# Cross attention on one core: spreading the column maxima with four small matmuls instead of diagonals

**Profiler page.** The page is one execution under the profiler, slowest core; times in us unless marked ns, Lnnn a source line. Parts: engine busy times, 40 slices in busy tenths (PEclk is TensorE's granted clock), DMA queues, the critical chain, the costliest instruction groups (busy, mean ns, idle before and its releaser), DMA issues. The chain is left out here.

```text
span 2042.0 us, 26815 instructions
## 1 busy us (share of the span) xinstructions
PE 1979.8 (97%) x9676; PEld 1517.7 (74%) x9676; DVE 1237.8 (61%) x1308; ACT 991.4 (49%) x1077; POOL 742.2 (36%) x329
## 2 busy tenths in 40 slices
PE   8999999889999999999999999998999999999998
PEld 6888888766666666666666666545889999999876
DVE  4322221257777767777777787786746666666555
ACT  4111111156666656666666666653534444545442
POOL 0000000027877777877677786661000000000200
PEclk9999999999999999999999999999999999999999
DMA  7334312400011100211012200014735444444462
GB/s 288 124 124 146 120 62 103 170 34 21 27 67 68 49 27 27 95 55 41 21 47 93 67 9 6 0 57 170 282 125 187 178 178 179 177 180 179 155 231 72
DMA packets 63002, 216.67 MB, mean 106 GB/s; under 512 B 5376, under 2 KB 23296, under 8 KB 55488
## 3 DMA queue, kind: packets, MB, share of 16 engines
q1 hardware_dynamic: 62912, 215.54, 29.6%
HBM read 179.34 MB, written 36.18 MB: 106 GB/s over the span
## 5 line engine op out<-in xcount | busy, mean ns | idle before, releaser
L688 POOL TENSOR_TENSOR xa_sums<-xa_sums,stage 128x1024 f32<-128x1024 f32 x150 | 362.1, 2414 | 80.6 <-ACT stage L632 75.8
L878 PE MATMUL xa_o_ps<-stage,xa_v 128*128 128x512 f32 x768 | 363.8, 597 | 6.9 <-ACT stage L632 6.9
L746 DVE TENSOR_TENSOR xa_peak<-xa_s_ps,xa_peak 128x1024 f32<-128x1024 f32 x224 | 274.2, 1224 | 140.7 <-PE xa_s_ps L113 139.9
L111 PE MATMUL xa_s_ps<-xa_qT_hi,split 128*128 128x512 f32 x544 | 312.4, 574 | 10.1 <-ACT xa_rows L608 4.6
L608 ACT ACTIVATE xa_rows<-xa_s_ps 128x1024 f32<-128x1024 f32 x208 | 213.3, 1026 | 144.6 <-DVE xa_peak L746 114.7
L765 DVE TENSOR_TENSOR xa_rows<-xa_rows,xa_r_ps 128x1024 f32<-128x1024 f32 x208 | 248.4, 1195 | 0.0
L878 PEld LDWEIGHTS xa_o_ps<-stage,xa_v 128*128 128x128 f32 x768 | 144.5, 190 | 130.0 <-issue 110.6
L113 PE MATMUL xa_s_ps<-xa_qT_hi,split 128*128 128x512 f32 x544 | 214.8, 395 | 0.0
L112 PE MATMUL xa_s_ps<-xa_qT_lo,split 128*128 128x512 f32 x544 | 212.4, 391 | 0.0
L688 POOL TENSOR_TENSOR xa_sums<-xa_sums,xa_probs 128x1024 f32<-128x1024 f32 x75 | 179.0, 2386 | 28.1 <-ACT xa_probs L632 24.2
L632 ACT ACTIVATE stage<-xa_rows 128x1024 f32<-128x1024 f32 x144 | 152.2, 1057 | 68.3 <-DVE xa_rows L765 66.4
(11 more groups left out here) (296 smaller groups left out, 4548.9 us busy)
## 6 DMA issues: line engine op xcount, KB each, us to landing
pair_raw<-in_w_qk SPq DMA_DIRECT2D x15, 2048.0 KB, 7.8
pair_raw<-in_w_gv SPq DMA_DIRECT2D x15, 2048.0 KB, 7.7
full<-in_wo SPq DMA_DIRECT2D x16, 1024.0 KB, 5.1
pair_raw<-in_w_out SPq DMA_DIRECT2D x16, 1024.0 KB, 5.0
xa_w_raw<-in_wq SPq DMA_DIRECT2D x15, 1024.0 KB, 5.4
full<-in_ctxT SPq DMA_DIRECT2D x7, 2048.0 KB, 8.4
kT_hi_scratch<-kv_k_hi SPq DMA_DIRECT2D x32, 256.0 KB, 2.1
kT_lo_scratch<-kv_k_lo SPq DMA_DIRECT2D x32, 256.0 KB, 2.1
```

The costliest lines, as they stand in the source:

```text
L111: pe.matmul(out, w_hi, m_hi, start=first, stop=False)
L688: pool.tensor_tensor(sums[:, :, :], sums[:, :, :], probs[j % KEEP], ALU.add).then_inc(added, 1)
L746: dve.tensor_tensor(peak[:, :, :], s_ps[:, 2 * b:2 * b + 2, :], peak[:, :, :], ALU.max).then_inc(peak_done, 1)
L878: last = pe.matmul(o_ps[:, :], v[:, at], probs[j % KEEP][:, t, :], start=j == 0 and t == 0, stop=j == J - 1 and t == 1)
```

**Old kernel.**

| | before |
|---|---|
| time, median of 3 runs | 2048.74 us (2046.92 to 2051.0) |
| the profiled execution's own time | 2043.84 us |
| its span in the profile | 2042.0 us |
| TensorE matmul busy | 1979.8 us (97%) |
| VectorE busy | 1237.8 us (61%) |
| ScalarE busy | 991.4 us (49%) |
| GpSimd busy | 742.2 us (36%) |

**Reference program.**

```python
def _L0_xattn_ref(latents, context, Wq, Wk, Wv, Wo):
    ...
    hidden_states = jnp.concatenate([context, latents], axis=1)      # 4352 rows
    q = (latents @ Wq).reshape(b, q_len, N_KV_HEADS, N_GROUPS, HEAD_DIM)
    k = (hidden_states @ Wk).reshape(b, kv_len, N_KV_HEADS, HEAD_DIM)
    v = (hidden_states @ Wv).reshape(b, kv_len, N_KV_HEADS, HEAD_DIM)
    scale = 1.0 / math.sqrt(HEAD_DIM)
    scores = jnp.einsum('bqhgd,bkhd->bhgqk', q, k) * scale
    attn = jax.nn.softmax(scores.astype(jnp.float32), axis=-1).astype(q.dtype)
    out = jnp.einsum('bhgqk,bkhd->bqhgd', attn, v)
    ...
    return out @ Wo
```

**Patch.**

`max_q` goes to TensorE itself. For each block of 128 queries a matmul has one column of `max_q`, read 128 times with a stride of zero, as its stationary side and the identity as its moving side, so that its product holds the block's maxima in every partition. The four diagonals of ScalarE, their buffer and their semaphore are gone. FILL, the number of query groups ahead of the spread, goes from 12 to 8. The reduction now waits for the spread of the unit before it, since that still reads `max_q`.

```diff
-FILL = 12
+FILL = 8
...
-        def act_diag(act, n):
-            act.wait_ge(max_ready, n + 1)
-            for b in range(W // P):
-                act.activation(diag[:, b * P:(b + 1) * P], ident[:, :], ACT.Copy,
-                               scale=max_q[:, b:b + 1]).then_inc(diag_ready, 1)
...
             if has_next:
-                act_diag(act, n + 1)
                 act_output(act, n, not has_prev)
                 act_exp(act, n + 1, 0)
...
-        def dve_max(dve, n):
+        def dve_max(dve, n, first=False):
             dve.wait_ge(peak_turned, n + 1)
+            if not first:
+                dve.wait_ge(spread, n)
             dve.tensor_reduce(max_q[:, :], t_ps[:, :].rearrange("p (b n) -> p b n", n=P), AX.X, ALU.max).then_inc(max_ready, 1)
...
         def pe_spread(pe, n, first=False):
 
-            pe.wait_ge(diag_ready, (W // P) * (n + 1))
+            pe.wait_ge(max_ready, n + 1)
             if not first:
                 pe.wait_ge(shifted, J * n)
-            pe.matmul(r_ps[:, :], ones[:, :], diag[:, :], start=True, stop=True).then_inc(spread, 1)
+            for b in range(W // P):
+                last = pe.matmul(r_ps[:, b * P:(b + 1) * P], max_q[:, b:b + 1].to_broadcast([P, P]), ident[:, :],
+                                 start=True, stop=True)
+            last.then_inc(spread, 1)
```

More of the change, by code:

```diff
@@ L481, in cross_attention @@
         max_q = a.sb("max_q", [P, W // P])
-        diag = a.sb("diag", [P, W])
         o_raw = a.sb("o_raw", [P, W])
@@ L505, in cross_attention @@
         max_ready = a.sem("max_ready")
-        diag_ready = a.sem("diag_ready")
         spread = a.sem("spread")
@@ L669, in _ @@
                     act_weight(act, 2)
-            act_diag(act, 0)
             act_exp(act, 0, 0, True)
@@ L812, in _ @@
                     dve_query(dve, 1, 1)
-            dve_max(dve, 0)
+            dve_max(dve, 0, True)
             dve_shift(dve, 0, 0)
```

**Effect.** The change made the kernel a little faster, by less than 0.2%.

A forecast was written before the change was run, and what follows sets the result against it. TensorE was taken to bound the cross attention, so only its own work or waits count. Terms of -2.6 and +1.6 us sum to -1.0 us, forecast 2047.5 us, range 2044.0 to 2051.5 us.

The forecast's parts named there:

- The chain: At the two boundaries without query work, the spread starts 1.3 us earlier without the diagonals: 2.6 us saved.
- The other 14 boundaries: At boundaries with query work TensorE never waits for the diagonals; an earlier spread only reorders its work and gives nothing.
- The price: In TensorE's spread, eight 128 column records replace the wide float32 matmul: 0.1 us more, at 16 boundaries 1.6 us.
- The way to slower: Stride-zero float32 stationary loads stay in the open: 1.2 us per spread, 20 us in all, about 2067 us.
- perhaps 1 or 2 us more: Way to faster: shorter idle stretches at the last boundary also spare TensorE time behind it, by this size.

**Why the prediction was right, and where its sum was not.**

The main cause of the measured gain is idle time of TensorE at two of the 16 boundaries, those without query work. There the four diagonals of ScalarE, 1.3 us, stood between the maxima and the spread. Without them the wait in front of the spread fell from 4.2 to 1.6 us over both, 2.5 us in the traces, the largest term of the gain. With the change made at these two boundaries alone the kernel took 2041.99 us, against 2045.56 us before and 2043.38 us with the whole change, all in one set. The whole is 2.5 us in the traces: 2.5 us of chain and 1.5 us of clock gained, 1.6 us lost at the other boundaries (the terms are rounded).

**The chain, right.** The prediction took 1.3 us off each of two boundaries, 2.6 us in all. The traces show 1.27 us each, 2.5 us in all.

**The other 14 boundaries, right.** The prediction said that an earlier spread gives nothing there, since TensorE does the same work in another order. With the change left out of these 14 the kernel lost none of the gain: its median was 1.4 us lower than with the whole change, which the timed intervals don't tell apart, and in its trace the stretch over these boundaries was 1.8 us shorter (851.5 against 853.3 us). One trace leaves the earlier spread a small gain of its own: with 12 groups ahead of it in the changed kernel this stretch took 853.9 us.

**The price, right in size by luck, wrong in place.** The prediction added 1.6 us, as 0.1 us for each of 16 spreads, worked out from the 0.65 us of four transposes. From the first boundary to the fifteenth the changed kernel takes 1.6 us more in three traces (853.3 against 851.6 and 851.8 us). But a small spread costs only 0.03 to 0.04 us more in a plain unit (60.73 against 60.69 us), some 0.3 us in all, and eight groups ahead of the spread are no part of it: with 12 such a unit takes 60.79 us. The other 1.3 us stand at the two units in which TensorE's loop begins anew: 62.4 and 62.6 us, and 61.7 to 62.1 us before the change. There TensorE goes on 1.6 to 1.9 us after a 16 KB block of instructions has landed, and that transfer starts 6.1 to 6.2 us behind the boundary's transposes, not 5.4 to 5.5. With the small matmuls alone taken over, and diagonals and 12 groups kept, the ratio to the kernel before was 1.0009 (1.0 to 1.0018), 1.8 us slower at the edge of the noise. Why the transfer starts later stays open: going back to 12 groups did not take it away.

**The way to slower, not taken.** It had weight loads in the open, 1.2 us at each boundary. The trace has eight loads within 0.97 us and the eight matmul records within 1.05 us, beside 1.02 us for the wide matmul: the loads lie under the matmuls here, also with a stationary side read at a stride of zero. The Trainium skill, page "TensorE: Matmul & The Clock Gate", section "Part 2: What happens when you issue a matmul", says that the next tile's weights load while this tile's matmul runs. By that the trace agrees.

**The term that was mis-sized.** The prediction's sum was -1.0 us and its time 1.2 us below the kernel before; the traces show -2.5 us and the timed ratio 0.9985 (0.9978 to 0.9992) is -3.1 us, with 0.9991 and 0.9989 in two further sets. What was missing is TensorE's clock. The prediction named it only as "perhaps 1 or 2 us more", from shorter idle stretches at the last boundary, and left it out of the sum; the size came, but for another reason. In the projection behind the attention the stretch at half clock was 6.8 us in both executions before and 3.4 us in all three after, which is 1.4 us of the 2.5. The idle time in front of it was 5.0 us in all five, so this part isn't bought by shorter idle time. Of the 12 traces of the study with this idle time, the four in which the stretch lasted 6.8 us had the projection begin 0.7 to 1.0 us behind the stretch's start, and the eight in which it lasted 3.4 us at most 0.6 us behind it, or ahead of it. So it seems to come of where the end of the attention falls, though no run moved that alone. The diagonals need not go for it: the kernel before, with nothing but its idle time at the last boundary filled by matmuls that nothing reads, showed 3.4 us too (ratio 0.9985), and the changed kernel with 12 groups ahead of the spread instead of 8 showed 6.8 us again. How far this 1.4 us belongs to the change, and how far it is luck of place, isn't shown. In the last unit the clock gave 0.15 us on the mean of these traces; the changed kernel's executions lie between 51.4 us without half clock and 52.7 us with it.

That idle time itself buys the fall of the clock was shown where it is large. With no query work ahead of the spread the diagonals cost 35.6 us (2096.93 against 2061.35 us). Matmuls that nothing reads, put into the 2.1 us waits of the slower kernel, brought it to 2079.32 us with its chain unchanged: 17.6 us of the difference were clock, 18.0 us were chain, each known to about 3 us. The same page of the Trainium skill, section "Part 1: The HAM clock gate", says that the throttled state is the default and that activity releases it. By that the traces agree: these waits of 2.1 us were followed by 1.2 GHz at 12 of 16 boundaries, the same waits filled with matmuls at none.

**The range.** The prediction gave 2044.0 to 2051.5 us; the measured 2044.65 us lies 0.65 us above the lower end. In two further sets the changed kernel took 2043.38 and 2043.74 us, below that end, with the kernel before at 2045.56 and 2046.2 us and not at the 2048.74 us that the prediction started from.

**What to carry to other kernels.**

Before pricing a step taken out of a chain, find the places where the bounding engine really waits for it; here they were two of 16, and the other 14 only paid. A TensorE wait costs more than its length when the clock falls behind it (here it did behind 12 of 16 waits of 2.1 us), so price the matmuls that follow it too, and where the wait can't go, fill it with matmuls that nothing reads: with the change at the two boundaries alone and such fills the kernel took 2037.94 us, against 2043.74 us for the changed kernel in the same set. Differences of 0.1% show in the lengths of stages cut at the same instructions in several traces, not in the span of one pair: here two spans of the same kernel differed by 4 us.

**What the runs showed of the hardware.**

- Waits of 2.1 to 2.3 us, once in a unit of 64.5 us, were followed by a fall of the clock to 1.2 GHz for 3.4 us at 11 boundaries and for 6.8 us at the last, and by none at four; the waits of at most 1.0 us of the kernel with small matmuls had none behind them between 441 and 1370 us.
- A float32 matmul with one column of 128 values read at a stride of zero as its stationary side loads as fast as the plain one of the wide matmul: 190 ns a load against 192 ns, eight of them within 0.97 us.
- TensorE stood idle for 0.8 to 2.0 us where its loop of four units began anew, and the length depended on the kernel (1.7 us for the two places to 3.5 us). The idle time ended 1.6 to 1.9 us after a 16 KB block of the kind "instruction" had landed, at both places in all 14 traces.
